# Dense unread products ahead of two stages, longer row gathering, a shared-out rotary stage, and memory folding moved one stage forward

## What was changed

- Up-projection: once the convolution's last part is multiplied, TensorE issues five wide unread products, then waits for the reloaded data.
- Experts: the first twelve scatters and the last four count on semaphores of their own; when the twelve have landed TensorE issues seven wide unread products ahead of the first slot.
- Rotary stage: twelve unread products at its start; a ring of six gathered tiles instead of four; the loads of the later weights wait until twelve tiles of rows are added; the start's clears go from GpSimd to VectorE; the roots of the norms become a power on GpSimd (before: a root on ScalarE and a reciprocal on VectorE); the four transposes of the probabilities for each tile on VectorE become one, and ScalarE places the four blocks by copies; most lags are shorter by one.
- Memory read: folding the matrices, and normalising and turning the slots, go into the causal mixture (TensorE's part in place of four unread products, the rest to GpSimd and ScalarE), as do the layer norm's roots. In the loop, the lengths and the gate logits are computed transposed with 32-column products and turned on VectorE, the exponential sums its own total, and the division by it is done in the last addition.

```diff
         def _(pool):
             for t in range(T):
                 pool.indirect_dma_start(out=dram["routed_x"], out_offset=bass.IndirectOffsetOnAxis(ap=pos[:, t:t + 1], axis=0),
-                                        in_=XN[:, t, :], in_offset=None).then_inc(scattered.sem, 16)
+                                        in_=XN[:, t, :], in_offset=None).then_inc((most_scattered if t < T - 4 else scattered).sem, 16)
...
-            sp.wait_ge(scattered.sem, scattered.after(16 * T))
+            sp.wait_ge(most_scattered.sem, most_scattered.after(16 * (T - 4)))
+            sp.wait_ge(scattered.sem, scattered.after(16 * 4))
...
+            pe.wait_ge(most_scattered.sem, most_scattered.after(16 * (T - 4)))
+            keep_busy(k, pe, 7, 7)
...
+    def group(self, pool, g):
+        k, four = self.k, slice(4 * g, 4 * g + 4)
+        pool.wait_ge(self.stats_ready.sem, self.stats_ready.after(g + 1))
+        pool.tensor_scalar(k.rstd[:, four], k.mv[:, four, 1], EPS, None, ALU.add).then_inc(self.var_ready.sem, 1)
+        pool.wait_ge(self.var_ready.sem, self.var_ready.after(g + 1))
+        pool.tensor_tensor(k.rstd[:, four], k.rstd[:, four], k.half[:, 0:4], ALU.pow).then_inc(self.ready.sem, 1)
+
+    def finished(self):
+        for s in (self.stats_ready, self.var_ready, self.ready):
...
+    def power(self, pool, g):
+        pool.wait_ge(self.var_ready.sem, self.var_ready.after(g + 1))
+        r = self.k.rstd[:, 4 * g:4 * g + 4]
+        pool.tensor_tensor(r, r, self.k.half[:, 0:4], ALU.pow).then_inc(self.ready.sem, 1)
...
             def _(sp):
                 then.ones(sp)
+                sp.wait_ge(rows_added.sem, rows_added.after(T - 4))
                 for tag in ("f1", "a2", "f2"):
                     k.fetch(sp, tag)
 
             @block.gpsimd
             def _(pool):
                 def take(t):
-                    if t >= 4:
-
-                        pool.wait_ge(rows_added.sem, rows_added.after(t - 3))
-                    pool.indirect_dma_start(out=k.taken[:, t % 4, :], out_offset=None, in_=k.dram["routed_y"],
-                                            in_offset=bass.IndirectOffsetOnAxis(ap=k.token_row[:, t:t + 1], axis=0)).then_inc(taken[t % 4].sem, 16)
+                    n = t % RING_ROWS
+                    if t >= RING_ROWS:
+                        pool.wait_ge(rows_added.sem, rows_added.after(t - RING_ROWS + 1))
+                    pool.indirect_dma_start(out=k.taken[:, n, :], out_offset=None, in_=k.dram["routed_y"],
+                                            in_offset=bass.IndirectOffsetOnAxis(ap=k.token_row[:, t:t + 1], axis=0)).then_inc(taken[n].sem, 16)
...
-                for t in range(4):
-                    take(t)
-                pool.memset(QK[:, :, :], 0.0)
-                pool.memset(V[:, :, 1:HEADS, 16:HP], 0.0)
-                pool.memset(V[:, :, 0, 17:HP], 0.0)
-
-                pool.memset(V[:, :, 0, 16:17], 1.0).then_inc(zeros_ready.sem, 1)
-
-                pool.wait_ge(zeros_ready.sem, zeros_ready.after(1))
+                    pool.tensor_tensor(h, h, k.taken[:, n, :], ALU.add).then_inc(rows_added.sem, 1)
...
                     pool.wait_ge(turned_in.sem, turned_in.after(t + 1))
+                    if t == 0:
+                        pool.wait_ge(zeros_ready.sem, zeros_ready.after(1))
...
-                in_stages(k, (2, add_rows), (0, lambda t: take(t) if t >= 4 else None), (11, divide), (6, normalise), (8, rotate),
+                for t in range(6):
+                    take(t)
+                in_stages(k, (10, divide), (2, by_fours(lambda g: norm.power(pool, g))), (5, normalise), (7, rotate), (0, add_rows),
+                          (4, lambda t: take(t + 6) if t + 6 < T else None), (14, by_fours(lambda g: then.norm.power(pool, g))),
                           (18, lambda t: then.normalise(pool, t)))
...
                     last.then_inc(out_in.sem, 1)
 
+                keep_busy(k, pe, 3, 12)
                 k.arrived(pe, "a1")
                 pe.wait_ge(zeros_ready.sem, zeros_ready.after(1))
                 pe.wait_ge(fixed_ready.sem, fixed_ready.after(1))
-                in_stages(k, (10, scores), (7, turn), (19, lambda t: then.turn(pe, t)), (8, qkv), (13, project),
-                          (20, lambda t: then.values(pe, t)), (12, values))
+                in_stages(k, (9, scores), (6, turn), (19, lambda t: then.turn(pe, t)), (12, values), (7, qkv), (13, project),
+                          (20, lambda t: then.values(pe, t)))
...
-                    if t >= 5:
-                        act.wait_ge(pv_in.sem, pv_in.after(t - 4))
-                    act.copy(V[:, t % 5, :, 0:16], heads(ps[:, 2, 0:D])).then_inc(v_ready.sem, 1)
+                    if t >= 6:
+                        act.wait_ge(pv_in.sem, pv_in.after(t - 5))
+                    act.copy(V[:, t % 6, :, 0:16], heads(ps[:, 2, 0:D])).then_inc(v_ready.sem, 1)
...
-                in_stages(k, (7, spread_x), (19, lambda t: then.spread(act, t)), (8, values), (10, exps),
-                          (20, lambda t: then.keep(act, t)), (12, spread_out), (2, by_fours(lambda g: norm.root(act, g))),
-                          (13, by_fours(lambda g: then.norm.root(act, g))))
+                def place(t):
+                    act.wait_ge(probs_turned.sem, probs_turned.after(t + 1))
+                    if t >= 2:
+                        act.wait_ge(pv_in.sem, pv_in.after(t - 1))
+                    for b in range(B):
+                        rows = slice(32 * b, 32 * b + 32)
+                        last = act.copy(PB[rows, t % 2, :, rows], PC[rows, t % 2, :, :])
+                    last.then_inc(probs_ready.sem, 1)
...
+                in_stages(k, (6, spread_x), (19, lambda t: then.spread(act, t)), (11, place), (7, values), (12, spread_out), (9, exps),
+                          (20, lambda t: then.keep(act, t)))
...
+                dve.memset(QK[:, :, :], 0.0)
+                dve.memset(V[:, :, 1:HEADS, 16:HP], 0.0)
+                dve.memset(V[:, :, 0, 17:HP], 0.0)
+                dve.memset(V[:, :, 0, 16:17], 1.0).then_inc(zeros_ready.sem, 1)
...
                 def turn_probs(t):
                     dve.wait_ge(divided.sem, divided.after(t + 1))
                     if t >= 2:
-                        dve.wait_ge(pv_in.sem, pv_in.after(t - 1))
-                    for b in range(B):
-                        rows = slice(32 * b, 32 * b + 32)
-                        last = dve.transpose(PB[rows, t % 2, :, rows], SC[rows, t % 3, :, :])
-                    last.then_inc(probs_ready.sem, 1)
+                        dve.wait_ge(probs_ready.sem, probs_ready.after(t - 1))
+                    dve.transpose(PC[:, t % 2, :, :].rearrange("p h n -> p (h n)"), SC[:, t % 3, :, :].rearrange("p h n -> p (h n)")).then_inc(probs_turned.sem, 1)
...
-                in_stages(k, (11, sums), (12, turn_probs), (3, by_fours(lambda g: norm.invert(dve, g))),
-                          (14, by_fours(lambda g: then.norm.invert(dve, g))), (9, turn_qk), (10, shift), (8, rotate), (13, add), (2, note_rows),
+                in_stages(k, (10, sums), (11, turn_probs), (8, turn_qk), (9, shift), (7, rotate), (13, add), (1, note_rows),
...
+    def __init__(self, k, mem):
...
+
+    def lengths(self, dve):
+
+        dve.wait_ge(self.squared.sem, self.squared.after(1))
+        dve.tensor_reduce(self.length[:, :], self.squares[:, :, :], AX.X, ALU.add).then_inc(self.length_ready.sem, 1)
...
+    def normalise(self, pool):
+
+        self.k.arrived(pool, "a2")
+        pool.memset(self.VG[:, :, :], 0.0).then_inc(self.cleared.sem, 1)
+        pool.wait_ge(self.cleared.sem, self.cleared.after(1))
+        pool.wait_ge(self.length_ready.sem, self.length_ready.after(1))
+        pool.tensor_scalar(self.length[:, :], self.length[:, :], 1e-24, None, ALU.max).then_inc(self.cleared.sem, 1)
+        pool.wait_ge(self.cleared.sem, self.cleared.after(2))
+        pool.tensor_tensor(self.length[:, :], self.length[:, :], self.k.half[:, 0:4], ALU.pow).then_inc(self.cleared.sem, 1)
+        pool.wait_ge(self.cleared.sem, self.cleared.after(3))
+        for n, name in enumerate(("m1", "m2")):
+            m = self.k.w["a2"][name]
+            flat = m[:, :, :, :].rearrange("p g a d -> p g (a d)")
+            pool.tensor_tensor(flat, flat, self.length[:, :].unsqueeze(2).broadcast_to([P, 4, P]), ALU.mult).then_inc(self.slots_ready.sem, 1)
+            pool.wait_ge(self.slots_ready.sem, self.slots_ready.after(n + 1))
+        neg = m[:, :, :, 0:QD]
+        pool.tensor_scalar(neg, neg, -1.0, None, ALU.mult).then_inc(self.slots_ready.sem, 1)
+        pool.wait_ge(self.slots_ready.sem, self.slots_ready.after(3))
+        pool.memset(self.xt[C:P, :, :], 1.0).then_inc(self.cleared.sem, 1)
+        pool.wait_ge(self.cleared.sem, self.cleared.after(4))
+
+    def fold(self, pe):
+        k, ps, w = self.k, self.k.ps, self.k.w["a2"]
+        k.arrived(pe, "a2")
+        for n in range(4):
```

(137 more changed lines are left out.)

140 lines of the change are left out of this document (60 added, 80 removed).

## What the kernel has to compute

```python
# L0 token stage: down-projection, strided convolution, gelu, up-projection
return quick_gelu(y) @ w_up + b_up

# L0 experts: each token goes to one expert of eight
expert_idx = jnp.argmax(softmax(xt @ gate_w + gate_b), axis=-1)
for e in range(8):
    y = gelu(xt @ w1[e] + b1[e]) @ w2[e] + b2[e]
    out = jnp.where((expert_idx == e)[:, None], y, out)

# L1 attention: 12 heads of 16, rows of 32 tokens, rotary positions
q, k = _rope(q), _rope(k)
weights = softmax(einsum('bqhd,bkhd->bhqk', q, k) / sqrt(16), axis=-1)
return einsum(weights, v) @ proj_w.T + proj_b

# L1 feed-forward: a causal mixture of three 64-wide attentions (not changed itself)

# L2 attention: complex memory read, 8 heads, 64 slots of 32 complex numbers
pr, pi = _normalize(h @ W_real, h @ W_imag)
p = sigmoid(silu(h @ pw1 + pb1) @ pw2 + pb2) * 0.95
mr, mi = _normalize(m_real, m_imag)
raw = (1 - p) * (ov_re**2 + ov_im**2) + p / 32
attn = raw / (raw.sum(-1) + 1e-8)
out_h = attn @ values
gates = softmax(concat(out_h) @ gate_w.T + gate_b)
attn_out = sum_over_heads(out_h * gates) @ out_w.T + out_b
```

## The kernel as it stood

| what | value |
|---|---|
| time, median of 3 runs | 1217.07 us (1201.13 to 1265.81) |
| profiled execution, own time | 1199.45 us |
| span of its slowest core | 1197.7 us (cores 1177.8 to 1197.7) |
| PE busy | 899.3 us, 75% |
| PE weight loads busy | 755.2 us, 63% |
| DVE busy | 737.7 us, 62% |
| ACT busy | 397.4 us, 33% |
| POOL busy | 266.7 us, 22% |
| granted clock, core means | 0.845 to 0.859 |

### Profiler output for the unedited kernel

One profiled execution on the slowest core, in us unless ns is written; L12 is line 12 of the kernel. 1 busy time (PEld: TensorE's weight loads), 2 busy tenths in 40 slices (PEclk: granted clock), 3 DMA queues, 4 the chain that ended last, 5 costly groups with the idle time before them and its releaser, 6 DMA issues. The chain is left out here.

```text
span 1197.7 us, 25333 instructions; the slowest of 8 cores (1177.8 to 1197.7 us)
## 1 busy us (share of the span) xinstructions
PE 899.3 (75%) x10156; PEld 755.2 (63%) x10156; DVE 737.7 (62%) x2051; ACT 397.4 (33%) x908; POOL 266.7 (22%) x287
## 2 busy tenths in 40 slices
PE   5568868239994567877878899977597988964548
PEld 1346658139994355755665799966465878944537
DVE  3648866503343399975997399857658952127763
ACT  2347862112221233432221654423155333221012
POOL 1333442130003564440001044422302210000000
PEclk9689999559998698988995999978698986975558
DMA  8360000530004800000000000000000023000000
GB/s 216 77 213 4 4 3 31 194 119 21 21 21 124 261 19 3 2 2 1 1 1 1 1 2 2 1 1 1 1 1 1 1 106 158 1 1 4 5 0 7
DMA packets 23834, 48.80 MB, mean 41 GB/s; under 512 B 7665, under 2 KB 18982, under 8 KB 22918
## 3 DMA queue, kind: packets, MB, share of 16 engines
q1 hardware_dynamic: 22182, 44.04, 11.8%
q0 software_dynamic: 1536, 3.15, 0.8%
HBM read 40.10 MB, written 7.08 MB: 39 GB/s over the span
## 5 line engine op out<-in xcount | busy, mean ns | idle before, releaser
L592 PE MATMUL psum<-f_xt_slot,f_slot_w 128*128 128x128 f32 x552 | 67.3, 280 | 0.0
L592 PEld LDWEIGHTS psum<-f_xt_slot,f_slot_w 128*128 128x128 f32 x552 | 65.3, 197 | 0.5 <-ACT f_xt_slot L623 0.5
L658 DVE TENSOR_TENSOR f_y<-psum,f0b_w 128x192 f32<-128x192 f32 x23 | 8.2, 357 | 68.0 <-PE psum L604 68.0
L604 PE MATMUL psum<-f_slot_w,f_hidden 128*128 128x192 f32 x276 | 48.5, 326 | 0.0
L838 DVE BATCH_NORM_STATS2 bn_stats<-residual 128x6 f32<-128x192 f32 x100 | 35.8, 359 | 14.1 <-POOL residual L1128 11.1
L604 PEld LDWEIGHTS psum<-f_slot_w,f_hidden 128*128 128x128 f32 x276 | 44.4, 190 | 0.0
L346 PE MATMUL psum<-f_xt,f_w 128*128 128x256 f32 x168 | 43.8, 412 | 0.5 <-PEq L1028 0.5
L1122 POOL DMA_INDIRECT taken_rows<-routed_y,token_row x16 | 16.0, 1000 | 126.0 <-POOLq L552 123.3
L1368 PE MATMUL psum<-f_xt,f_wqk 128*128 128x128 f32 (+1 forms) x256 | 37.5, 298 | 3.9 <-DVE f_probs_blocks L1486 3.9
L1177 PE MATMUL psum<-a_w,a_xt 128*128 128x384 f32 (+1 forms) x128 | 40.2, 464 | 0.0
L645 DVE COPY f_slot_w<-f0a_w 128x1536 f32 x23 | 21.8, 954 | 29.5 <-PE psum L592 28.8
(11 more groups left out here) (516 smaller groups left out, 2552.1 us busy)
## 6 DMA issues: line engine op xcount, KB each, us to landing
f0a_w<-in_f0a_w SPq DMA_DIRECT2D x1, 6144.0 KB, 23.1
f0b_w<-in_f0b_w SPq DMA_DIRECT2D x1, 5376.0 KB, 19.3
f_w<-in_f_w SPq DMA_DIRECT2D x1, 4096.0 KB, 18.5
tok_x<-in_tok_x SPq DMA_DIRECT2D x4, 896.0 KB, 14.2
f2late_w<-in_f2late_w SPq DMA_DIRECT2D x1, 3072.0 KB, 11.6
routed_x<-tok_zeros SPq DMA_DIRECT2D x1, 2208.0 KB, 19.9
routed_y<-f_y SPq DMA_DIRECT2D x23, 96.0 KB, 1.6
a_w<-in_a_w SPq DMA_DIRECT2D x3, 576.0 KB, 5.3
```

The lines of the kernel that those rows point to most:

```text
L592: last = pe.matmul(ps[:, 2 + 2 * (s % 2) + f // HALF, f % HALF * P:(f % HALF + 1) * P], w1s[:, s % RING, c, f * P:(f + 1) * P], XT[:, s % ...
L604: last = pe.matmul(ps[:, 6 + s % 2, 0:D], hid[:, s % 2, f * P:(f + 1) * P], w2s[:, s % RING, f, :], start=(f == 0), stop=(f == NF - 1))
```

## On the chip

Run time went down by 4.0%.

The changed kernel takes 1160.6 us (median of 4 runs, 1159.9 to 1160.9). Against the kernel before it takes 0.960 of the time, with a 95% interval of 0.949 to 0.971. That ratio fits the two lowest of the first runs of the kernel before, 1201 and 1217 us. Its 21 later runs took 1194 to 1202 us, with a median of 1199.2; against these the time is 0.968, 38.6 us less, and this is the figure to compare with a forecast made from the profiled 1199 us. In some executions of any of these kernels the cores of one die show a lower clock and the time is longer, and those are left out of the comparisons.

What follows compares the result with a forecast made beforehand. Chains of short steps over sixteen tiles: one full step's time and the first tile's passage count. 7 + 12 + 3 + 10 - 4 + 4 + 3 = 35 us off 1199 gives 1165, likeliest 1168 us, range 1145 to 1192.

Steps and rivals of the forecast that it cites:

- the start of the rotary stage: Six tiles in flight, weight loads held back and a lag less bring the first transpose and next tiles 7 us forward.
- the memory loop: Memory read's loop: the shorter gate chain gives 4 us.
- the unread products: First slot's products take about half of 4.79 us at high clock; with the up-projection 3 us, less some overhang.
- The 3 us added: Whole kernel: other executions lie a little higher than the profiled one, so 1168 us is likeliest instead of 1165.
- the rotary steps: Full steps of 7.7 us in the rotary stage: 12 us from fewer probability transposes, about 3 us from removed roots.
- The share-out: Rotary steps: four VectorE transposes become one, placing copies go to ScalarE; 26 us for sixteen tiles, 12 us counted.
- the roots and their table loads: Rotary steps: removing the roots, with their table loads, gives about 3 us more.
- The memory block's start: From the block's start to the first tile's transpose in the memory read: of 11 us some 10 go.
- folding in the causal mixture: Causal mixture pays about 4 us: folding replaces unread products but the second tile's scores wait for the copies.
- the gate chain: Memory read's loop: this chain gets shorter, which gives 4 us.
- The way to the other side: ScalarE's copies and GpSimd's powers limit the rotary step, wide products delay the first slot: 1203 us; chance of slower 0.04.

Runs made afterwards that it cites:

- the other execution of the same stage: The changed kernel with only the operand roles of the memory loop's small products swapped back: 1165 and 1170 us, its unchanged rotary stage 127.1 us.

## Review

### Why the prediction was right, and where its terms were wrong

The change made the kernel 3.2% faster: 1160.6 us, where before ran in about 1199. The prediction said 1168, with 1145 to 1192. Its sum of 35 us is close to what the stages lost, 34 us (5.9 + 8.6 + 7.6 + 10.7 + 1.2), but two of its five parts were far off, in opposite directions. It counted 7 us for the start of the rotary stage, 15 for its steps, 6 for the start of the memory block less what the folding costs, 4 for the memory loop and 3 for the unread products; the steps gave 8.6 us and the loop 10.7. That these two errors, of 6.4 and 6.7 us, cancel is luck. The 3 us added because other executions would lie higher than the profiled one were not there: the changed kernel's runs spread over 1.0 us.

**The main cause.** Work was taken off the engine that was full in two stages, VectorE in the rotary steps and TensorE in the memory loop, and work was moved out of a stretch between two stages in which the tiles waited for it. The largest single pieces, each with the number that shows it:

- The share-out of the transposes in the rotary stage is worth 13.3 us. Before, VectorE was busy for 7.4 of the 7.7 us of a full step. It turned 32 x 384 four times in a tile, 0.556 us each, and now turns 128 x 384 once in 0.523 us; ScalarE copies the four blocks. With the four transposes put back alone, the stage went from 128.7 to 141.9 us and the kernel to 1177 us.
- The memory loop's small products are worth 9.9 us. With only their operand roles swapped back, the loop went from 110.6 to 120.6 us.
- The folding of the memory's matrices moved one stage ahead is worth 7.6 us net. From the end of the causal mixture to the memory read's first transpose it took 12.5 us before and takes 1.8 us after; the causal mixture pays 2.3 us for it and the read's first pass 0.7. These are stage times of the two kernels; no run took the folding alone.
- The rotary stage's first transpose comes 5.9 us sooner after the expert slots.

Against these stands a cost, TensorE's pauses in the rotary stage, 9.1 us in sum.

**The start of the rotary stage: right.** Forecast 7 us, measured 5.9. With the weight loads issued at the start again, alone, it grew by 2.4 us. So less than half of it is the held-back loads; the rest comes with the six gathered tiles, the moved clears, the shorter lags and the power, which no run here took apart.

**The rotary steps: sized wrongly.** The prediction counted 12 us for the share-out, out of VectorE's 26, and 3 us for the roots and their table loads. The share-out gave 13.3, so the cut to less than half was well judged: late steps of the changed kernel last 6.6 to 7.4 us, with TensorE busy for 5.6 to 6.4 of them and VectorE for 5.0 to 5.7, where an early step takes 5.0. The roots gave nothing that could be measured: with them back on ScalarE the stage took 125.4 us, not more than the 127.1 and 128.7 of two executions of the changed stage. But the stage gained only 8.6 us in all, as a cost stood against it that the sum didn't have. The step of the forecast that failed is that holding the weight loads back is a pure gain: it had them as a cost of the stage's start alone. They are 10 MB and run for some 35 us wherever they are put. In the changed kernel they run at 420 to 455 us, through the middle of full steps, and there TensorE stood still for 9.1 us in sum, in the middle of rows of products, with no operand missing; two steps took 9 and 13 us instead of 5 to 6 (core 2). With the wait that holds the loads taken out, the pauses fell to 4.0 us and the stage to 122.0 us, and the kernel took 1157.2 us (1154.6 to 1161.8): the hold costs 6.7 us in the steps, or 5.1 against the other execution of the same stage, and gives 2.4 at the start. With 4 MB of them moved to a later stage, pauses of 5.7 us and a stage of 124.5 us stood between. In these pauses TensorE waits for its next instructions, which come through the same DMA engines as the weights, in 88 packets of 16 KB. Each of the 212 pauses of 0.9 us and more, over nine kernels, ends 0.9 to 1.6 us after such a packet's end, and they stand at fixed places of TensorE's stream, 126 products apart, which move when products ahead of them are taken out. The longest of the changed kernel, 4.58 us, had begun 1.4 us before its packet moved. That the packet came late because the engines were full of weights is the reading that fits the runs with the loads moved; what orders the queues no run shows. With the loads at the start and steps of 7.7 us, as in the kernel before, there were no pauses; with the loads at the start and steps of 5 to 6 us there were 4.0 us of them.

The Trainium skill, page "Runtime: NRT & Kernel Launch", section "Instruction fetch mechanics", says that each engine's sequencer fetches its instructions in blocks of 16 KiB through a DMA queue of its own while it runs, and calls the cost mostly hidden. The trace agrees on the packets' size, 16 KB. The cost was not hidden here: a pause of 1.50 us with idle DMA engines, and of 4.58 us with full ones.

**The memory block's start: right.** Forecast 10 us less, with 4 us for folding in the causal mixture; measured 10.6 less, and 2.3 + 0.7 more. By what the mixture pays the 2.3 us was not taken apart.

**The memory loop: forecast much too small.** The prediction gave 4 us and reasoned from the gate chain on VectorE and ScalarE. But TensorE was busy for 115 of the loop's 121 us at full clock, so only less work on TensorE could shorten it by much, and the change took 16 us of its work away. A product loads one operand as weights and streams the other. The old form loaded the data as 128 columns of weights, to stream 2 or 8 columns through them. The new one loads 32 columns of the constant matrix and streams 32 columns of the data, four times as often, and costs less than half: 7.3 us against 15.2 for the lengths and 7.3 against 16.9 for the logits, over the loop. With the shorter gate chain kept and the roles swapped back, the loop was at 120.6 us, so the gate chain is left with 0.7 us. How much of the gain comes from the narrower loads and how much from the narrower products was not taken apart.

The Trainium skill, page "TensorE: Matmul & The Clock Gate", section "LDWEIGHTS (loading the stationary operand)", says that a weight load's time goes by its number of columns and not by its rows. The trace agrees in the direction: a load of 128 columns shows 192 ns, one of 32 columns 112 ns, so the time falls by less than the columns do.

**The unread products: smaller than counted, and perhaps negative.** Forecast 3 us, and 1.2 were measured up to the end of the slots. In the slots they do what was expected: the first slot's products take 2.95 us instead of 4.79, and the slots 112.5 instead of 114.2 us; the wide products run right up to the first slot's transpose, which comes 0.9 us later than before; without the sets it still came 0.4 us later, so 0.5 us of that is theirs. The forecast's half of 4.79 us for the first slot's products was a little low. But without all three sets the kernel took 1153 to 1160 us, not more than with them, as the rotary stage was 7.6 us shorter than in the changed kernel, and 6.0 shorter than in the other execution of the changed stage. Taking out only the set ahead of the rotary stage gave 124.9 us for that stage, and twelve narrow products in its place 125.9, with cores spread over 5 to 10 us. The pauses were 3.7 us without all three sets, against 9.1 and 7.5 with them, each in one profiled execution. The sets shift the places at which TensorE waits for instructions; whether that is why the pauses were shorter stays open.

**The way to the other side** was that ScalarE's copies and GpSimd's powers become the limit. The copies take 32.5 us of ScalarE's time in the stage, in which ScalarE is busy for 65 of 132 us, and did not bind it. The first slot was not delayed beyond 0.5 us by the wide products.

### What to carry to other kernels

Before pricing a stage, look at which engine is full in that stretch: here TensorE at 95% in the memory loop made a 16 us cut of its work worth 10 us and a shorter chain on the other engines worth under 1. When a small product loads data as weights only to stream a few columns, swap the operands in 32-column pieces. A large load that is not needed yet is not free beside a stage of many small products, which has to fetch its instructions meanwhile: put it where TensorE is idle or has long instructions, and look for waits of TensorE in the middle of a row of products when it is moved. Here 4 MB moved into the memory read took 4 us off the rotary stage and put 1.1 us on the memory read.

### What the runs showed of the hardware

**TensorE's pauses in the middle of a row of products**, 1.0 to 1.9 us with idle DMA engines (21 of them in the kernel with the loads at the start) and up to 4.58 us with full ones in the changed kernel, 6.67 us with the four transposes back. They stand at places 126 products apart in the rotary stage, and each ends 0.9 to 1.6 us after the end of a 16 KB instruction packet. Behind the pause of 4.58 us the granted clock was 0.50 in the next five microseconds; behind the one of 1.50 us it stayed at 1.00, as behind 20 of those 21. So a long pause costs more than its length: over the kernels run, 5.4 us more pauses go with 7.6 us more of the stage.

**An operation of VectorE stretched by one of GpSimd.** In the loop of the changed kernel, core 2, an operation on 128 x 8 elements takes 1.23 us:

```profile
701.07 1.27 POOL L2436 TENSOR_TENSOR a_attn<-a_overlap 128x512 f32<-128x512 f32 x1 [2.30 <-ACT a_overlap L2554]
701.13 1.23 DVE L2613 SCALAR_TENSOR_TENSOR a_alpha<-a_lengths,a_inverse_rest 128x8 f32<-128x8 f32 x1
```

Both end within 0.03 us, at 702.34 and 702.36. All sixteen of this line on core 2, with the shortest, median and longest in ns:

```profile
L2613 DVE SCALAR_TENSOR_TENSOR a_alpha<-a_lengths,a_inverse_rest x16: 167/1236/1267, 661.5 to 750.3; 128x8 f32<-128x8 f32 x16
```

Twelve of the sixteen, on every core, overlap GpSimd's operation of that line, start after it and end 0.02 us behind it; the four that meet none of its operations there take 0.17 us. So 15.1 us of VectorE's 91.8 are this one line, where sixteen times 0.17 us would be 2.7. What the difference costs the loop no run shows.

The Trainium skill, page "SBUF — State Buffer", section "SBUF: two separate sides", says that VectorE and GpSimd share one pair of ports by an exclusive lock, also where VectorE's operation reads two operands from SBUF, and that the second to start waits until the first is done. The trace agrees: 1.23 us against 0.17.
